# A recurrent layer and an attention layer on one core: new x and its statistics made per expert tile, normalisation on VectorE, routing in two halves

**Profile.** How to read it: one execution, slowest core, us unless ns; L and a number is a source line. 1 busy time by engine, 2 the same in 40 slices (tenths; PEclk the granted TensorE clock), 3 DMA queues, 4 the chain that set the end, 5 groups by cost and what they waited for, 6 DMA issues and landing times.

```text
span 1055.8 us, 20309 instructions
## 1 busy us (share of the span) xinstructions
PE 950.1 (90%) x5675; PEld 726.6 (69%) x5676; DVE 867.5 (82%) x1412; ACT 648.6 (61%) x1655; POOL 616.0 (58%) x396
## 2 busy tenths in 40 slices
PE   0769999799999999991798999999999999999994
PEld 0335555499999999991775667666766666666663
DVE  6857989656666666666839999999999999999996
ACT  1346777444334444342765888887787788877874
POOL 0075566112222222220005899999999999999997
PEclk9879999999999999995557999999999999999997
DMA  9960000011111111116000000000000000000001
GB/s 262 219 206 25 28 30 30 4 31 38 36 36 36 33 33 33 33 30 170 11 1 2 11 12 22 20 20 20 20 16 5 20 20 20 20 20 20 10 1 30
DMA packets 61072, 43.21 MB, mean 41 GB/s; under 512 B 7128, under 2 KB 54498, under 8 KB 61040
## 3 DMA queue, kind: packets, MB, share of 16 engines
q1 hardware_dynamic: 56720, 34.38, 13.1%
q0 software_dynamic: 4320, 8.43, 2.5%
HBM read 20.97 MB, written 17.83 MB: 37 GB/s over the span
## 4 chain that ended last, share of the span: by engine, by line
PE 40%; DVE 35%; issue 16%; SPq 3%; DMA 3%; POOL 2%; ACT 1%; DVEq 1%; POOLq 0%; ACTq 0%
PE bank L1279 12%; PE bank L1290 12%; DVE work L1042 10%; DVE work L1046 9%; PE bank L1209 5%; PE bank L1319 4%; DVE bank L1050 2%; DMA xs<-work 2%; SPq L375 2%; PE bank L1233 2%; PE bank L1234 1%; DVE work L1077 1%; DVE st_all L788 1%; DVE work L907 1%; PE bank L1350 1%
## 5 line engine op out<-in xcount | busy, mean ns | idle before, releaser
L1319 PE MATMUL bank<-work,l_sb 128*128 128x512 f32 x512 | 247.3, 606 | 0.3
L501 POOL TENSOR_TENSOR work<-work 128x2048 f32<-128x2048 f32 x49 | 184.3, 3762 | 98.1 <-ACT work L691 98.1
L479 POOL DMA_INDIRECT gs<-work x71 | 69.1, 974 | 198.3 <-DVE work L967 180.0
L1209 PEld LDWEIGHTS bank<-l_sb,wts 128*128 128x128 f32 x1024 | 134.2, 194 | 58.3 <-issue 42.0
L509 POOL TENSOR_TENSOR work<-work 128x512 f32<-128x512 f32 x128 | 163.2, 1275 | 9.8 <-ACT work L667 7.2
L667 ACT ACTIVATE work<-bank,work 128x128 f32<-128x128 f32 x512 | 146.1, 371 | 28.9 <-PE bank L1209 28.2
L1042 DVE TENSOR_TENSOR work<-bank,work 128x2048 f32<-128x2048 f32 x64 | 146.2, 2284 | 0.6
L1046 DVE TENSOR_REDUCE work<-work 128x256 f32<-128x2048 f32 x64 | 145.2, 2269 | 0.1
L1319 PEld LDWEIGHTS bank<-work,l_sb 128*128 128x128 f32 x512 | 90.5, 193 | 77.3 <-issue 57.7
L1209 PE MATMUL bank<-l_sb,wts 128*128 128x128 f32 x1024 | 136.9, 277 | 3.0 <-ACT work L667 3.0
L1279 PE MATMUL bank<-work 128*128 128x128 f32 x1136 | 139.6, 277 | 0.0
(11 more groups left out here) (176 smaller groups left out, 1506.6 us busy)
## 6 DMA issues: line engine op xcount, KB each, us to landing
xs<-work SPq DMA_DIRECT2D x8, 580.5 KB, 12.8
work<-xs SPq DMA_DIRECT2D x71, 64.5 KB, 1.8
x_all<-in_x SPq DMA_DIRECT2D x8, 512.0 KB, 7.2
wts<-gs SPq DMA_DIRECT2D x8, 512.0 KB, 7.5
work<-s_all SPq DMA_DIRECT2D x16, 256.0 KB, 2.4
out<-wts SPq DMA_DIRECT2D x16, 256.0 KB, 2.3
wts<-in_w1b SPq DMA_DIRECT2D x1, 2322.0 KB, 17.6
l_sb<-in_l SPq DMA_DIRECT2D x3, 512.0 KB
```

The costliest lines, as they stand in the source:

```text
L501: nc.gpsimd.tensor_tensor(a[:, :, 0:HD, :].rearrange("p h d g -> p h g d"), a_b, v_b, ALU.mult).then_inc(b_av.sem, 1)
L1209: last = mm(dst[:, j * P:(j + 1) * P], src[:, j * P:(j + 1) * P], rhs, start=True, stop=True)
L1319: mm(banks[4 + k % 2][:, :], l_sb[n - 1][:, e, :], xT[p] if n == 1 else h1s[e % 2], start=True, stop=True).then_inc(b_h.sem, 1)
```

**Starting point.**

| what | value |
|---|---|
| time, median of 3 runs | 1058.82 us (1057.61 to 1061.88) |
| profiled execution, its own time | 1057.58 us |
| its span in the profile | 1055.8 us |
| PE, DVE, ACT, POOL busy | 90%, 82%, 61%, 58% |
| chain that ended last, by engine | PE 40%, DVE 35%, issue 16% |
| largest lines of that chain | PE L1279 12%, PE L1290 12%, DVE L1042 10%, DVE L1046 9% |

**Reference program.**

```python
def _L0_ffn_ref(x, W1, b1, W2, b2):          # E = 8 experts, hidden 512, TOP_K = 2
    h = jnp.mod(x_flat[:, :TOP_K].sum(axis=1).astype(jnp.int32), E)
    sel = jnp.stack([h, jnp.mod(h + 1, E)], axis=1)
    def step(acc, params):
        e, W1e, b1e, W2e, b2e = params
        w = jnp.any(sel == e, axis=1).astype(x.dtype) / TOP_K
        y = jnp.maximum(x_flat @ W1e + b1e, 0.0) @ W2e + b2e
        return (acc + w[:, None] * y, None)
def _L1_ffn_ref(x, gate_w, gate_b, w1, b1, w2, b2, w3, b3):   # dense over 8 experts
    probs = jax.nn.softmax(x @ gate_w.T + gate_b, axis=-1)
    _, topi = jax.lax.top_k(probs, K)
    onehot = jax.nn.one_hot(topi, E, dtype=probs.dtype)
    cw = jnp.einsum('bske,bsk->bse', onehot, probs[..., :K])
    ...
x = L0_attn_x
xn = _layernorm(x, axis=-1)
s = _L0_attn_ref(xn, ...)                    # linear recurrence over 256 tokens, 16 heads
g = _silu(_L0_ffn_ref(xn, ...))
x = x + s * g
xn = _layernorm(x, axis=-1)
s = _L1_attn_ref(xn, ...)                    # softmax over the 16 heads of each token
g = _silu(_L1_ffn_ref(xn, ...))
x = x + s * g
```

**Change tried.** In the attention stage s (now already halved) is also stored to a DRAM table sx, whose other half is a copy of x. In the expert stage GpSimd gathers the sx rows of a tile three tiles ahead, multiplies and adds, VectorE takes mean and variance, and the rows of 130 numbers (new x, mean, variance) are scattered. Behind the stage these rows are loaded; ScalarE takes the square roots, VectorE the reciprocals and all normalisation. The logits go to two PSUM banks, and each half of the tokens is routed by itself, the second half inside the second layer's first block. The diff, cut:

```diff
+    RX = P + 2
     xs = nc.dram_tensor("xs", [NTL * P, RW], fp).ap()
-    gs = nc.dram_tensor("gs", [ntok, P], fp).ap()
+    sx = nc.dram_tensor("sx", [ntok, 2 * P], fp).ap()
+    gs = nc.dram_tensor("gs", [ntok, RX], fp).ap()
...
+        xrow = sb("xrow", [P, NTILE, RX])
+        x_all = xrow[:, :, 0:P]
         s_all = sb("s_all", [P, NTILE, P])
...
-        GROUPS = ((0, 1), (1, 3), (3, 5), (5, 8))
+        HALF = NB // 2
+        GROUPS = ((0, 1), (1, 2), (2, 4), (4, 6), (6, 8))
 
 
         x_in = [sem(f"x_in{c}") for c in range(NX)]
...
+            sp.dma_start(sx[:, P:2 * P], x).then_inc(sx_in, 16)
+
+            def store_s(n):
+                sp.wait_ge(a_bo.sem, a_bo.at(n, 1))
+                sp.dma_start(sx_v[:, n * TB:(n + 1) * TB, 0:P], s_all[:, n * TB:(n + 1) * TB, :]).then_inc(sx_in, 16)
+
+            for n in range(NB - 2):
+                store_s(n)
 
 
...
+            for n in range(NB - 2, NB):
+                store_s(n)
             with sp.Fori(1, NI - 1) as i:
...
-                sp.dma_start(g_all[:, c * CH:(c + 1) * CH, :], g_v[:, c * CH:(c + 1) * CH, :]).then_inc(g_in[c], 16)
+                sp.dma_start(xrow[:, c * CH:(c + 1) * CH, :], g_v[:, c * CH:(c + 1) * CH, :]).then_inc(g_in[c], 16)
 
...
             store(0)
+            sp.wait_ge(b_cw, 2)
             with sp.Fori(1, (NB - 2) // 2) as r:
...
             for n in range(NB - 4, NB):
                 add_bias(n)
 
-            def scatter_g(k, u):
+            def gather_sx(k, u, loads):
+
+                pool.wait_ge(e_ld[u], loads * 16)
+                pool.sem_inc(pool_turn, 1)
+                nc.gpsimd.indirect_dma_start(sxg[u], None, sx, bass.IndirectOffsetOnAxis(xsb[u][:, P:RW].bitcast(i32), 0),
+                                             bounds_check=ntok - 1, oob_is_err=False).then_inc(e_gx[u], 16)
+
+            def new_rows(k, u, loads):
+
                 pool.wait_ge(e_g.sem, e_g.at(k, 1))
+                pool.wait_ge(e_gx[u], loads * 16)
+                nc.gpsimd.tensor_tensor(gout[u], gout[u], sxg[u][:, 0:P], ALU.mult).then_inc(e_gs.sem, 1)
+                pool.wait_ge(e_gs.sem, e_gs.at(k, 1))
+                nc.gpsimd.tensor_tensor(row[u][:, 0:P], gout[u], sxg[u][:, P:2 * P], ALU.add).then_inc(e_x.sem, 1)
+
+            def scatter_rows(k, u):
+                pool.wait_ge(e_st.sem, e_st.at(k, 1))
                 pool.sem_inc(pool_turn, 1)
-                nc.gpsimd.indirect_dma_start(gs, bass.IndirectOffsetOnAxis(xsb[u][:, P:RW].bitcast(i32), 0), gout[u], None,
+                nc.gpsimd.indirect_dma_start(gs, bass.IndirectOffsetOnAxis(xsb[u][:, P:RW].bitcast(i32), 0), row[u], None,
                                              bounds_check=ntok - 1, oob_is_err=False).then_inc(e_sc[u], 16)
 
-            with pool.Fori(0, NI - 1) as i:
+            AHEAD = 3
+
+            def tile0(k, u, loads, first=False, left=AHEAD):
+                new_rows(k, u, loads)
+                if not first:
+                    scatter_rows(k - 1, (u - 1) % NU)
+                if left >= AHEAD:
+                    gather_sx(k + AHEAD, (u + AHEAD) % NU, loads + (u + AHEAD) // NU)
+
+            pool.wait_ge(sx_in, 16 * (NB + 1))
+            for u in range(AHEAD):
+                gather_sx(u, u, 1)
+            for u in range(NU):
+                tile0(u, u, 1, first=(u == 0))
+            with pool.Fori(1, NI - 1) as i:
                 for u in range(NU):
-                    scatter_g(i * NU + u, u)
+                    tile0(i * NU + u, u, i + 1)
             for u in range(REST):
-                scatter_g(NTL - NU + u, u)
+                tile0(NTL - NU + u, u, NI, left=REST - 1 - u)
+            scatter_rows(TL - 1, REST - 1)
 
...
-                av_(s_all[:, tiles(n), :], byt(banks[6][:, :]), ACT.Copy).then_inc(a_se.sem, 1)
+                av_(s_all[:, tiles(n), :], byt(banks[6][:, :]), ACT.Copy, scale=0.5).then_inc(a_se.sem, 1)
 
...
             act.wait_ge(e_yv.sem, e_yv.at(TL - 1, 1))
             av_(the[LB], ye[LB], ACT.Tanh, scale=0.5).then_inc(e_th.sem, 1)
 
-            def deviations1(t0, t1, n):
-                act.wait_ge(var2_ready, n)
-                av_(rstd_all[:, t0:t1], mv_all[:, t0:t1, 1], ACT.Sqrt, bias=eps1[:, 0:1]).then_inc(sd2_ready, 1)
-
-            def normalise1(i):
-                if i >= 2:
-                    act.wait_ge(b_xT.sem, b_xT.at(i - 2, 1))
-                for j in range(TB):
-                    t = i * TB + j
-                    r = av_(xn1[i % 2][:, j, :], x_all[:, t, :], ACT.Identity, scale=rstd_all[:, t:t + 1], bias=nmr_all[:, t:t + 1])
-                r.then_inc(b_xn.sem, 1)
+            def deviations1(c0, c1):
+                for c in range(c0, c1):
+                    act.wait_ge(g_in[c], 16)
+                t_ = slice(c0 * CH, c1 * CH)
+                av_(rstd_all[:, t_], xrow[:, t_, P + 1], ACT.Sqrt, bias=eps1[:, 0:1]).then_inc(sd2_ready, 1)
 
             def relu_hidden(i, n, e, edge=False):
                 k = hid(n, e, edge)
...
+                if n + 1 < len(GROUPS):
+                    deviations1(*GROUPS[n + 1])
                 for i in range(c0 * CH // TB, c1 * CH // TB):
-                    normalise1(i)
-                    if i:
-                        copy_xT(i - 1)
-            copy_xT(NB - 1)
-            exp_gate()
-            copy_kv(0, 0, True)
+                    copy_xT(i)
+                    if i == HALF + 1:
+                        exp_gate(0)
+                    if i == HALF + 2:
+                        copy_kv(0, 0, True)
             relu_hidden(0, 1, 0, edge=True)
             layer1(0, 0, first=True)
...
-            def tile0(k, u, first=False, copy=True):
+            def stats1(k, u):
+
+                dve.wait_ge(e_x.sem, e_x.at(k, 1))
+                v.bn_stats(st1[u % 2], row[u][:, 0:P]).then_inc(e_bn.sem, 1)
+                dve.wait_ge(e_bn.sem, e_bn.at(k, 1))
+                dve.sem_inc(st_turn, 1)
+                v.bn_aggr(row[u][:, P:RX], st1[u % 2]).then_inc(e_st.sem, 1)
+
+            def tile0(k, u, first=False, copy=True, second=False):
                 b = u % 2
                 dve.wait_ge(e_h.sem, e_h.at(k, 2))
                 for c in range(FC):
...
                     class_weights(k + 2, b)
                 if not first:
                     silu0(k - 1, (u - 1) % NU)
+                if not first and not second:
+                    stats1(k - 2, (u - 2) % NU)
 
             last_biases0()
             dve.wait_ge(we_in, WE_ALL)
...
             for u in range(REST):
                 tile0(NTL - NU + u, u, copy=(u < REST - 2))
             outputs0(TL - 1, LB)
+            stats1(TL - 2, REST - 2)
             silu0(TL - 1, REST - 1)
-
-
-            dve.wait_ge(a_bo.sem, a_bo.at(NB, 0))
-
-            def residual0(c):
-                c_ = slice(c * CH, (c + 1) * CH)
-                dve.wait_ge(g_in[c], 16)
-                link(v.scalar_tensor_tensor(s_all[:, c_, :], s_all[:, c_, :], 0.5, g_all[:, c_, :], ALU.mult, ALU.mult))
-                link(v.tensor_tensor(x_all[:, c_, :], x_all[:, c_, :], s_all[:, c_, :], ALU.add))
-                stats(c)
-
-            def variances1(t0, t1):
-                dve.drain()
-                mean_var(t0, t1)
-                dve.sem_inc(var2_ready, 1)
-
-            def norms1(t0, t1, n):
-                t_ = slice(t0, t1)
-                dve.wait_ge(sd2_ready, n)
-                link(v.reciprocal(rstd_all[:, t_], rstd_all[:, t_]))
-                v.scalar_tensor_tensor(nmr_all[:, t_], mv_all[:, t_, 0], -1.0, rstd_all[:, t_], ALU.mult, ALU.mult).then_inc(norm_ready, 1)
-
+            stats1(TL - 1, REST - 1)
+
+            def normalise1(i):
+                for j in range(TB):
+                    t = i * TB + j
+                    r = v.tensor_scalar(xn1[i][:, j, :], x_all[:, t, :], xrow[:, t, P:P + 1], rstd_all[:, t:t + 1], ALU.subtract, ALU.mult)
+                r.then_inc(b_xn.sem, 1)
 
             v.tensor_scalar(hbp[:, :], bp_bc, 0.5, None, ALU.mult)
             for n, (c0, c1) in enumerate(GROUPS):
+                t_ = slice(c0 * CH, c1 * CH)
                 for c in range(c0, c1):
-                    residual0(c)
-                    if c == c0 and n > 1:
-                        b0, b1 = GROUPS[n - 1]
-                        norms1(b0 * CH, b1 * CH, n)
-                variances1(c0 * CH, c1 * CH)
-                if n == 0:
-                    norms1(0, c1 * CH, 1)
-            norms1(GROUPS[-1][0] * CH, NTILE, len(GROUPS))
+                    dve.wait_ge(g_in[c], 16)
+                dve.wait_ge(sd2_ready, n + 1)
+                link(v.reciprocal(rstd_all[:, t_], rstd_all[:, t_]))
+                for i in range(c0 * CH // TB, c1 * CH // TB):
+                    normalise1(i)
 
             own_at = {}
...
-            def route():
+            def route(half):
 
                 lg, ex, first_, second, low, eq = gw
                 m_, r_, z_, z2 = sm
-                every = [P, NTILE, E]
```

(88 more changed lines are left out.)

**Forecast.** The prediction took GpSimd to become the expert stage's bound at 4.5 us per tile against TensorE's 3.68: 1059 - 24 (passage) + 58 (tiles) + 5 (late stores) = 1098 us, range 1040 to 1130.

**Outcome.** The kernel now needs 1.6% more time.

| | before | after |
|---|---|---|
| time, median | 1058.21 us | 1075.13 us (1073.92 to 1077.37, 4 runs) |
| ratio to before | | 1.0155, 95% interval 1.0125 to 1.0186 |
| span of the profiled execution | 1055.8 us | 1073.8 us |
| expert stage, first transpose to start of last scatter | 211.49 to 477.23: 265.7 us | 214.99 to 512.68: 297.7 us |
| passage, from there to the second product of block 0 | to 562.15: 84.9 us | to 578.96: 66.3 us |

The kernel became slower by 17 us. The four differences add up to the 18.0 us by which the spans differ: 3.5 before the expert stage, +32.0 in it, -18.6 in the passage, +1.2 behind. So both halves of the forecast happened, a gain in the passage and a larger loss in the tiles, but the loss was about half of what was forecast.

The account below looks back on a forecast made before the run.

Parts of the forecast that it names:

- TensorE bound the expert stage, and GpSimd would bind it instead: First layer's expert stage: TensorE sets the 3.68 us period before; GpSimd at 4.5 us per tile becomes the bound after.
- Two indirect DMAs cost GpSimd 3.58 us, a tile 4.5, the stage loses 58 us: Expert stage: 3.58 us for two DMAs plus 0.9 for two operations, against 3.68 per tile; 71 x 0.82 = 58 us lost.
- The other side: Expert stage: short DMA gaps, GpSimd 3.1 us per tile, TensorE still bound, stage +5 us, 1040 us; faster by over 0.5%: 0.21.
- 128x128 operations on GpSimd at 0.45 us, VectorE's 0.55 us absorbed by its waits: Each expert tile: two GpSimd operations estimated at 0.9 us together; VectorE's added 0.55 us nearly absorbed by its waits.
- The passage is bound by TensorE at 2.45 us per block and gives about 24 us: Between expert stage and second layer: sixteen blocks take 39 us, second routing half 8, product(0,1) starts near 538; gain 24 us.
- Five more us at the stage's start for the late stores: Start of the expert stage: waiting for the late stores costs about 5 us more.

**Why the prediction was right in direction and wrong in size.**

**The main cause of the measured outcome: each of the 71 expert tiles takes about 4.07 us instead of 3.68, so the expert stage takes 297.7 us instead of 265.7, and the shorter passage gives back only 18.6 of these 32.0 us.** (The longer steps make 27.8 of the 32.0 us; the other 4.2 pass before the first scatter.) Two limits hold the tile at that, and each holds it without the other. GpSimd, which before had one scatter per tile, now has two indirect DMAs (1.06 and 1.0 to 1.3 us, with gaps of 0.40 and 0.31) and two 128x128 operations (0.46 each). And a slot's way round, two tile steps from a transpose over SiLU, new rows or statistics, scatter (2.4 us to landing) and reload (2.6 to 3.0 us) to the transpose of the tile in the freed slot, takes 7.5 to 7.7 us, where two steps of 3.68 leave 7.36. With GpSimd's two operations left out the kernel stayed at a ratio of 1.0104; with 8 slots instead of 6 it stayed at 1.0083; with both it fell to 0.9824, and the stage to 267.5 us.

Point by point:

- *TensorE bound the expert stage, and GpSimd would bind it instead, so the kernel gets slower.* Direction right. TensorE now stood idle between tiles, and with 8 slots GpSimd alone is the chain.
- *Two indirect DMAs cost GpSimd 3.58 us, a tile 4.5, the stage loses 58 us.* This is the step that failed, in size. It rested on the last two scatters of the kernel before, which started 1.79 us apart, with the second called already released. It was not: VectorE's SiLU for it ended at 476.35 us, and the scatter began at 477.23, 0.88 us after its signal. The scatter before it had the same 0.88 us from its signal (474.56 to 475.44). So the 0.82 us gap was mostly the way from another engine's signal to the start of the DMA; where the DMA is released early, only 0.31 us lie between two, and they start 1.36 us apart (302.30 and 303.66 in the changed kernel). In such a round of 4.10 us the two DMAs with all gaps around them take 3.1 us and not 3.58, and the two operations 1.0 us, near the 0.9 forecast. A tile took 4.07 us on average, 0.39 more than before and not 0.82. The stage lost 32.0 us and not 58.
- *The other side: two indirect DMAs follow each other at little over their busy time, GpSimd needs 3.1 us, and the kernel ends at 1040 us.* The short gap came true, with 0.31 us. But GpSimd's round is 4.10 us all the same: a gap of 0.40 us lies ahead of the scatter, and 60 of the 71 gathers ran beside VectorE's copy of the class's weights and took 1.25 us in the median, while the 11 others took 1.01.
- *Only GpSimd was counted as a new limit.* The loop through the slots was left out. It holds the stage at 4.1 us per tile by itself: that is what the kernel without GpSimd's two operations measured, with a stage of 296.5 us. The change lengthened it: VectorE takes a tile's statistics one tile after its SiLU, and the scatter waits for them; and the reload, which landed in 1.8 us before, took 2.6 to 3.0 us in the chain of the changed kernel.
- *128x128 operations on GpSimd at 0.45 us, VectorE's 0.55 us absorbed by its waits.* Right: the operations took 0.46 us, VectorE's two statistics instructions 0.28 and 0.18 with 0.16 between them, and with the statistics left out the kernel had a ratio of 1.0137 (1.0099 to 1.0174) to the kernel before, against 1.0155 with them.
- *The passage is bound by TensorE at 2.45 us per block and gives about 24 us.* The pace was right, the sum too high: 18.6 us. Gates ended at 561.8, 49.1 us after the last scatter's start, near the 53 us forecast; but the second half of the routing took 17.1 us instead of 8: 3.7 of the difference were a wait for ScalarE's exponential, and 5.3 were three operations slowed beside GpSimd's. Routed ahead of the first product it took 8.1 us, and the passage got 3.4 us shorter.
- *Five more us at the stage's start for the late stores.* The stage began 3.5 us later, and its first outputs 4.7 us later (222.23 against 217.53), though part of that is TensorE's clock, 0.81 against 0.91 between 210 and 240 us.

**What to carry to other kernels.**

An engine at 2 tenths busy is not free capacity when what is added is issue-heavy: count starts per period, busy time and gaps together, and take the gap from a pair whose second was released long before. Then look for every loop with a fixed number of buffers whose length the change touches, and divide its length by the steps that it has: if two limits stand near the same number, removing one shows almost nothing, and only removing both tells. Where work is put "in the shadow" of another stage, check which engine will run beside it; here a routing half cost double, by 5.3 us because another engine's operations ran at the same time and by 3.7 because its exponential stood behind other work.

**What the runs showed of the hardware.**

- An indirect DMA on GpSimd is busy 0.97 to 1.06 us where nothing disturbs it, and the next one starts 0.30 to 0.31 us after it; the start comes 0.88 us after a signal from VectorE, and behind GpSimd's own operations it came 0.85 us after the start of one that took 0.46 us (a gap of 0.40), but with a gap of only 0.16 behind one that took 0.80 us. So part of the gap hides behind longer work: a third 128x128 operation lengthened the 4.07 us round by only 0.07 us (58 tiles in 240 us instead of 59), with a gap of 0.16 behind it.
- VectorE and GpSimd slow each other. One VectorE multiplication of 128x256 with both inputs in SBUF took 3.85 us beside a GpSimd multiplication and 0.43 us without; a GpSimd addition of 128x128 took 0.80 instead of 0.46 us beside VectorE's 128x1032 copy, and the copy 0.91 instead of 0.70. GpSimd's gathers took 1.25 us in the median beside that copy and 1.01 without. With 8 slots only 20 of the 71 gathers ran beside it, and 97 of the 142 operations did, at 0.80 us in the median: the collision had moved, not gone. The Trainium skill, page "SBUF — State Buffer", section "Who interferes with whom", says that a VectorE instruction with two SBUF inputs contends with a GpSimd instruction that reads SBUF. The trace agrees, with the 3.85 us against 0.43. The same section of the Trainium skill says of VectorE in a two-port mode that whoever issues first keeps the shared pair of ports for its whole instruction. No run here shows by what rule the ports change hands for this multiplication, but it fits: the 3.85 us end 0.27 us after GpSimd's operation does.
- When a tile's reload was late by 0.24 or 0.32 us, TensorE then stood 0.73 or 0.75 us more between the late transpose and the outputs behind it: a small lateness cost more than itself. Gaps of 0.17 to 0.75 us also stood behind transposes that had not visibly waited, which no run here explains.
- TensorE was granted 0.50 of its full clock, its lower level of 1.2 GHz, during the gates in both kernels (in the changed one from 520 to 560 us, all four windows of 10 us with 9.2 to 10.0 us busy). In the changed kernel it was near full clock again between 570 and 580 us (0.98), when the second layer ran; in the kernel before it was 0.99 in that same window.
